# A graph network and a mixture of experts in one kernel: five pieces of work change places at the seam and around blocks 3 to 5

## The diff under test

On TensorE, in group 15's step, block 0's transposes go in front of group 14's logits, with a wait until ScalarE has read the bank that they write. On VectorE, in the same step, the low part of block 0 goes in front of group 14's routing, and the norm of block 1 and group 14's `route_prob` go behind `layer_e`. On ScalarE there, group 14's `gate_exp` goes behind block 0's first relus. On VectorE, block 5's `shift` goes between the two halves of block 2's `finish`, and on ScalarE all four products of block 3 go between block 4's relus (before, two of them stood ahead of these). And the split of the gate's weights, `gate_parts`, goes forward within step 1 on VectorE, behind the second `layer_d`.

```diff
--- before.py
+++ after.py
@@ -633,11 +633,11 @@
                     layer_c(i + 1, range(J1 - 1))
                 if last:
                     xe_high(0)
-                    gate_exp(i - 1)
                 layer_e_turned(i)
                 if last:
                     act.wait_ge(b1_set, 1)
                     hidden(0, 0)
+                    gate_exp(i - 1)
                 if not last:
                     layer_c(i + 1, range(J1 - 1, J1))
                 if 0 <= i - 1 < THIRDS:
@@ -659,7 +659,7 @@
                 times_prob(0, t)
             for n in range(2, NB):
 
-                late = range(0 if n == 3 else TILES[n - 1] - 2, TILES[n - 1])
+                late = range(0 if n in (3, 4) else TILES[n - 1] - 2, TILES[n - 1])
                 for piece in range(len(BLOCKS[n])):
                     hidden(n, piece, late if n > 2 and piece == 0 else ())
                 if n + 1 < NB:
@@ -669,7 +669,7 @@
                         times_prob(1, t)
                 if HEADS < n + 2 < NB:
                     norm(n + 2)
-                if n > 2:
+                if n > 3:
                     for t in range(TILES[n] - 2):
                         times_prob(n, t)
             for t in range(2):
@@ -1073,6 +1073,8 @@
                 if slots:
                     slot_second(g - 1)
                 layer_d(i, 1)
+                if i == 1:
+                    gate_parts()
                 if slots:
                     slot_third(g - 1)
                 if not last:
@@ -1097,14 +1099,10 @@
                     layer_d(i, 3)
                 if last:
                     norm(0)
-                    route_begin(g)
                     xe_low(0)
-                    route_end(g)
-                    route_prob(g)
+                    route(g)
                 if 3 <= i < 3 + E:
                     w1_low(i - 3)
-                if i == 1:
-                    gate_parts()
                 if thirds:
                     gate_third(g)
                     route_logits(g)
@@ -1132,9 +1130,10 @@
                     layer_c(i + 1, range(J1 - 1))
                 if thirds:
                     route_next(g)
+                layer_e(i)
                 if last:
                     norm(1)
-                layer_e(i)
+                    route_prob(g)
                 if not last:
                     layer_c(i + 1, range(J1 - 1, J1))
 
@@ -1168,7 +1167,9 @@
                     if n == 2 and h == 0:
                         for half in halves(n):
                             add_bias(n, half)
-                if HEADS < n + 2 < NB:
+                    if n == HEADS - 1 and h == 0:
+                        shift(n + 2)
+                if HEADS < n + 2 < NB and n != HEADS - 1:
                     shift(n + 2)
                 if 2 < n < NB - 2 and n != HEADS - 1:
                     xe_low(n + 1)
@@ -1435,8 +1436,9 @@
                     layer_e(i, range(1))
                     gate_t(i - 1, last)
                     layer_e(i, range(1, J2))
+                    pe.wait_ge(xn2_t_set, i - THIRDS)
+                    transposes(0)
                     gate_logits(i - 1)
-                    transposes(0)
                     layer_e_turned(i)
                     hidden(0, 0)
                     gate_counts(i - 1)
```

## What the kernel has to compute

```python
weighting = adj * adj
h = relu(weighting @ (norm(x) @ W1)); h = relu(weighting @ (h @ W2)); x = x + weighting @ (h @ W3)
z = norm(x)
probs = softmax(z @ gate_w + gate_b); idx = argmax(probs); prb = probs[idx]
pos = (cumsum(one_hot(idx)) * one_hot(idx)).sum(-1) - 1      # place within the expert
kept = pos < C                                               # C = 1280 rows for each expert
y = (relu(z @ w1[idx] + b1[idx]) @ w2[idx] + b2[idx]) * prb * kept
out = x + nan_to_num(y)
```

## The kernel as it stood

| what | value |
|---|---|
| median of 3 runs | 398.52 us |
| the profiled execution, its time | 398.88 us |
| the profiled execution, its span | 397.1 us |
| TensorE busy | 385.0 us (97%) |
| VectorE busy | 312.2 us (79%) |
| ScalarE busy | 260.6 us (66%) |
| GpSimd busy | 181.3 us (46%) |
| mean granted TensorE clock | 0.993 |

### Its profile

The page is one execution under the profiler, slowest core; times in us unless marked ns, Lnnn a source line. Parts: engine busy times, 40 slices in busy tenths (PEclk is TensorE's granted clock), DMA queues, the critical chain, the costliest instruction groups (busy, mean ns, idle before and its releaser), DMA issues. The chain is left out here.

```text
span 397.1 us, 7765 instructions
## 1 busy us (share of the span) xinstructions
PE 385.0 (97%) x2653; PEld 337.5 (85%) x2653; DVE 312.2 (79%) x1171; ACT 260.6 (66%) x554; POOL 181.3 (46%) x192
## 2 busy tenths in 40 slices
PE   8999999999999999999999999999999999999991
PEld 7788888888888888888888887999799998989891
DVE  4777987987887897897887876789786767677774
ACT  4566567567567567567567534565888888888761
POOL 2221335335335335335435351357776475566565
PEclk9999999999999999999999999999999999999997
DMA  7791524424423423221211206105312132311001
GB/s 222 262 335 42 174 78 123 136 68 120 139 71 110 142 73 108 89 75 46 84 50 30 58 22 164 36 10 146 102 48 68 29 87 61 90 60 34 4 11 46
DMA packets 50200, 36.27 MB, mean 91 GB/s; under 512 B 4644, under 2 KB 44554, under 8 KB 50160
## 3 DMA queue, kind: packets, MB, share of 16 engines
q1 hardware_dynamic: 39216, 25.98, 22.2%
q0 software_dynamic: 4608, 6.64, 5.2%
q10 hardware_dynamic: 6336, 3.15, 2.7%
HBM read 19.52 MB, written 19.17 MB: 97 GB/s over the span
## 5 line engine op out<-in xcount | busy, mean ns | idle before, releaser
L474 POOL DMA_INDIRECT out<-y,res_row x80 | 80.9, 1011 | 44.7 <-issue 28.6
L431 POOL DMA_INDIRECT slots<-row,slot_no x64 | 64.7, 1012 | 38.6 <-DVE slot_no L921 17.6
L523 ACT ACTIVATE h_h<-bank 128x512 fp32r<-128x512 f32 x64 | 38.3, 598 | 60.1 <-PE bank L1194 60.1
L1406 PE MATMUL bank<-w_sb,hid 128*128 128x128 f32 x640 | 76.5, 276 | 1.0 <-ACT hid L601 0.7
L1406 PEld LDWEIGHTS bank<-w_sb,hid 128*128 128x128 f32 x640 | 73.7, 192 | 1.9 <-ACT hid L601 0.9
L601 ACT ACTIVATE hid<-bank,b_t 128x512 f32<-128x512 f32 (+1 forms) x100 | 55.6, 602 | 19.7 <-PE bank L1194 19.7
L1190 PE MATMUL bank<-ah_h,gw_h 128*128 128x512 f32 x128 | 53.6, 419 | 0.1
L438 POOL TENSOR_TENSOR row<-ve,minus_half 128x4 f32<-128x4 f32 x16 | 16.3, 1021 | 76.0 <-DVE ve L798 76.0
L1191 PE MATMUL bank<-ah_h,gw_l 128*128 128x512 f32 x128 | 50.8, 397 | 0.0
L1194 PE MATMUL bank<-ah_l,gw_h 128*128 128x512 f32 x128 | 50.6, 396 | 0.0
L757 DVE SCALAR_TENSOR_TENSOR h_l<-bank,h_h 128x512 fp32r<-128x512 f32 x64 | 43.5, 681 | 1.3 <-ACT h_h L523 1.2
(11 more groups left out here) (154 smaller groups left out, 900.7 us busy)
## 6 DMA issues: line engine op xcount, KB each, us to landing
slots<-no_row SPq DMA_DIRECT2D x4, 1320.0 KB, 8.6
row<-in_x SPq DMA_DIRECT2D x16, 256.0 KB, 3.2
out<-row SPq DMA_DIRECT2D x16, 256.0 KB, 2.4
taken<-slots SPq DMA_DIRECT2D x15, 264.0 KB, 3.1
xin<-in_x ACTq DMA_DIRECT2D x12, 256.0 KB, 2.8
w_in<-in_L_ffn_w SPq DMA_DIRECT2D x8, 256.0 KB, 3.7
w_sb<-in_L_ffn_w SPq DMA_DIRECT2D x8, 256.0 KB, 4.0
taken<-slots SPq DMA_DIRECT2D x10, 132.0 KB, 3.1
```

The lines of the kernel that those rows point to most:

```text
L431: nc.gpsimd.indirect_dma_start(out=slots, out_offset=bass.IndirectOffsetOnAxis(slot_no[g % ROWS][:, j:j + 1], 0), in_=row[g % ROWS][:, j, ...
L474: nc.gpsimd.indirect_dma_start(out=out_rows, out_offset=bass.IndirectOffsetOnAxis(res_row[n % YR][:, t:t + 1], 0), in_=y[n % YR][:, t, :], ...
L523: nc.scalar.activation(h2_h[:, k, :], ps_d[k % 2][:, :], ACT.Relu).then_inc(h2_h_set, 1)
L1406: op = mm(dst, hid[:, k, t * P:(t + 1) * P], w2_sb[:, e, k, :], start=k == 0 and t == 2 * half and col == 0, stop=k == FC - 1 and t == 2 * ...
```

## Forecast, written ahead of the run

TensorE, busy 385.0 of 397.1 us, was taken to bound the kernel, so only shorter waits help. Terms: -1.78 + 0.3 - 0.2, about -1.6 us, from 398.5 to 396.9 us, range 396.0 to 398.1.

## Measured

Run time stayed within half a per cent, down by 0.42%.

The changed kernel took 397.15 us (median of 11 runs, 396.39 to 397.44), the kernel before 398.69 us (median of 11). The ratio is 0.9958, with a 95% interval of 0.995 to 0.9966: faster by 0.42%, or 1.5 us by the medians. The profiled execution's span went from 397.1 to 395.3 us.

A forecast was written before the change was run, and what follows sets the result against it.

The forecast's parts named there:

- Block 4's wait goes: Between block 4's transposes and the next hidden matmul: with an earlier shift, most of TensorE's lost 1.78 us goes.
- Block 5 takes 0.3 us back: In block 5: VectorE's finishes and next norm move up only some 0.8 us, so about 0.3 us returns as wait.
- The seam brings 0.2 us: At the seam: third hidden matmul 0.8 us sooner, but VectorE's residual stays near 250.75 and limits; 0.2 us gained.
- gate_parts brings nothing: In gate_parts' step: VectorE has no slot work, and low parts have slack where it goes; counted as nothing.
- The way to a slower kernel: At block 4: shift's input late, VectorE stands before finish, low part 2 us later; about 399.9 us; chance of slower 0.11.

## Looking back

### Why the total came out near the forecast, and which terms did not

The forecast was 396.9 us, from 398.5, with TensorE's waits as the only thing that can move the end. The measured time is 397.15 us against 398.69. The main cause is the earlier shift of block 5, the small VectorE operation that makes the bias for ScalarE's norm: moved alone, between the two finishes of block 2, it took the kernel to 397.33 us against 398.60, and the stretch from block 4's transposes to block 6's first hidden matmul from 17.55 to 15.99 us. Before, ScalarE stood idle for 2.10 us ahead of its norm of block 5, until VectorE had ended a second finish, with block 4's low part in it, that has nothing to do with the shift; block 4's relus stood behind that norm, and TensorE behind the relus. The Trainium skill (PSUM — Partial Sum Buffer, Engine vs sequencer instructions) states that the queues of ScalarE and VectorE are strictly first in, first out. The traces agree: the only edit of that run was the place in VectorE's program, and the norm started right behind ScalarE's work ahead of it, with no idle time.

- **Block 4's wait goes (-1.78 us): held.** The distance around block 4's output matmuls, from block 5's transposes (the forecast calls them block 4's) to block 5's first hidden matmul, fell from 5.71 to 3.93 us. The path was the one forecast: block 4's relus were to start near 278.1 and the fourth to end near 281.4, and they started at 277.44 and ended at 280.72, in a kernel that was 0.73 us ahead at block 4's transposes. Two details missed. The shift had stood 2.29 us behind the first finish (275.90 to 278.19), not 1.9. And the forecast priced the shift together with the move of all four products of block 3 between block 4's relus; with the shift alone 1.53 of the 1.78 us went.
- **Block 5 takes 0.3 us back: the term was mis-sized, it took 0.68.** The forecast let VectorE's finishes and the next norm move up by about 0.8 us. Counted from block 4's transposes, block 6's shift came only 0.60 us sooner (9.38 us behind them before, 8.78 after), and it held up the norm of block 6 and with that block 5's relus. What the forecast missed is that the moved products come late: VectorE's first finish of block 3 stood idle for 1.20 us until the second product, now behind two of block 4's relus, was there, and the second finish and block 6's shift followed without idle time. With the products put back and all else changed that wait was 0.44 us, and the shift came 1.51 us sooner than before. In the change block 6's shift starts at 283.10, only 0.15 us ahead of block 5's hidden layer; with the shift of block 5 alone it starts at 282.25, 1.64 us ahead of it. Block 5's outputs then took 0.45 us longer, and its hidden layer, for which the forecast had no term, 0.23 us longer, as the low part came late too. With block 6's shift also between two finishes the outputs' wait was gone, and the kernel took 396.48 us; with the products put back it took 396.49. So, by the distances, the products' move is a part of the change that costs time, 0.35 to 0.42 us of that stretch.
- **The seam brings 0.2 us: mis-sized, it brought 0.53.** The seam is the last group's step, in which block 0's transposes and hidden layer run. All times here count from group 14's turned transposes, as the changed kernel was 0.20 us ahead there already. Block 0's third hidden matmul came 0.87 us sooner, near the 0.8 of the forecast. But VectorE's residual came 0.44 us sooner too, where the forecast left it in place (250.75 against 250.80). The step that failed is VectorE's work between its low part of block 0 and the residual: for the forecast to hold it had to grow by some 0.75 us, and it grew by 0.43, from 4.63 to 5.06 us. That VectorE becomes the limit there was right: it has no idle time before the residual any more, and TensorE, 0.76 us ahead at the last group's transposes, lost 0.24 us in them. The low part itself waits for ScalarE's `xe_high`, which started 0.49 us after a copy of 0.59 us. The Trainium skill (ScalarE: Activation LUTs, What ACT_TABLE_LOAD costs) states that activations back to back overlap by about 93 ns; the trace agrees, with 0.10 us here. The loads behind came forward as well: block 4's norm on VectorE, which waits for its load, came 0.64 us sooner. Alone, the seam's part took the kernel to 398.09 us against 398.60; which of its five moves brings how much is not shown.
- **gate_parts brings nothing: wrong, 0.36 us of wait was there.** The forecast argued from the work that VectorE lacks in that step and had no row of it. TensorE started group 0's logits 0.60 us after the matmul ahead, where 0.24 is the plain pitch, as they need a VectorE result that stood right behind gate_parts. With gate_parts alone moved forward, step 1 fell from 14.87 to 14.51 us; the time, 398.30 against 398.60 us, agrees, but its interval reaches no change.
- **The way to a slower kernel** (the shift's input lands late and VectorE stands in front of the finish) did not come: VectorE went from the finish into the shift at 275.06 with no idle time.

The gains add up to 2.0 us by distances (1.14 for the blocks, 0.53, 0.33); the medians show 1.5, and the ratio's interval allows 1.4 to 2.0. The distances are of one profile each, and no run shows where the difference lies. The total came near because errors of both signs met: the give-back was too small by 0.38 us in the forecast and the two other gains too small by 0.33 us each. That they cancelled in part is luck; only the step at block 4 was right in path and size.

### What to carry to other kernels

Where an engine that is not the bottleneck works in program order, look for small instructions that start a long chain elsewhere and stand behind long ones that nobody waits for: a shift of 0.16 us, placed 2.3 us too late, cost TensorE about 1.5 us. When you move it, follow the same chain into the next block before you spread other work into the room gained: the products moved into it delayed the next block's shift and gave back 0.68 us, for 0.25 to 0.32 us saved. And credit each part of a joint edit by a run of its own; here the whole did well while one of its parts was, by the distances, a loss.

### What the runs showed that was not expected

TensorE reaches the turned transposes of step 0 at 24.52 to 25.22 us in eight profiles whose program up to there is the same, so two single spans tell no difference under about 0.7 us. Distances within a trace repeat far better: 17.55, 17.58 and 17.54 us for the blocks in the three kernels that leave them alone, 16.41 in both that move shift and products, 42.60 to 42.66 for the unchanged seam. A wait shows smaller in the brackets than it is: one of 0.36 us stood there as 0.20, as a 512-column matmul's row is 0.40 us long at a pitch of 0.23.
